# A four-layer graph network on one core: attention's loads by whole groups in two buffers, and one-hot tiles compared part by part

## What was changed

In attention the five loops are written out. Edge rows, spread rows, destination rows and resets are loaded by whole groups of five tiles into two buffers, two groups ahead; the destination row is no longer split by partitions. The gathers take their indices straight from the list, and do so in the last pass too, where the staging copies go. The one-hot tiles are compared by one tensor_tensor per part. The zeroing of spread_v moves from ScalarE's queue (5 stores) to SyncE's (85 stores, between those of blocks). The wait for cleared banks while blocks are built asks for the block that the four steps reach, not for four blocks ahead of the first. The first adjacency column of pass 4 is loaded right behind attention's loads, the others once the MLP's input is made, and the pass starts lot by lot. The layer norm behind pass 2 is opened and closed lot by lot between the products.

```diff
@@ GpSimd
-                def group(g, par, _):
-                    for b in range(GRP):
-                        eng.wait_ge(sem("idx_staged"), g * GRP + (staged + b + 1))
-                        nc.gpsimd.nop(nofuse=True)
-                        eng.wait_ge(sem("rows_turned"), (g + (base - 2)) * GRP + (b + 1))
-                        nc.gpsimd.nop(nofuse=True)
-                        fetch(par, b)
+                for g in range(GR):
                     for b in range(GRP):
+                        if g >= 2:
+                            eng.wait_ge(sem("rows_turned"), (g - 2) * GRP + (b + 1))
+                        at = g % 2 * GRP + b
+                        gather(rows[:, at, 0:d], tab, index[:, g * GRP + b:g * GRP + b + 1]).then_inc(sem(f"rows_landed{at}"), 16)
...
-                def part_gathers(g, part, first):
-                    a, b = PARTS[part]
-                    if not first:
-                        eng.wait_ge(sem("att_u_turned"), (g - 1) * 2 + (part + 1))
-                    nc.gpsimd.tensor_copy(idx[:, a:b], srcT[:, bass.ds(g * GRP + a, b - a)]).then_inc(sem("att_idx_staged"), 1)
-                    eng.wait_ge(sem("att_idx_staged"), g * 2 + (part + 1))
-                    nc.gpsimd.nop(nofuse=True)
-                    for i in range(a, b):
-                        gather(rows[:, i, :], u_table, idx[:, i:i + 1]).then_inc(sem(f"att_rows_landed{i}"), 16)
...
+                for g in range(GR):
+                    for part, (a, b) in enumerate(PARTS):
+                        if g >= 2:
+                            eng.wait_ge(sem("att_u_turned"), (g - 2) * 2 + (part + 1))
+                        for i in range(a, b):
+                            at = g % 2 * GRP + i
+                            gather(rows[:, at, :], u_table, srcT[:, g * GRP + i:g * GRP + i + 1]
+                                   ).then_inc(sem(f"rows_landed{at}"), 16)
@@ SyncE, attention_loads
-                def step(g, first, last):
-                    for part in range(2):
-                        c = g * 2 + (part + 1)
-                        eng.wait_ge(sem("e_turned"), c)
-                        edge_rows(g + 1, part)
-                        eng.wait_ge(sem("att_edges_mixed"), c)
-                        spread_rows(g + 1, part)
-                        if part == 0:
-                            dst_rows(g + 1, 1)
-                        elif not last:
-                            dst_rows(g + 2, 0)
-                        eng.wait_ge(sem("att_max_scanned"), c)
-                        load_keep(3, g + 1, part)
-                        if not first:
-                            sums_out(g - 1, part)
+                def dst_rows(g):
+                    at = g % 2 * GE
+                    eng.dma_start(dst_row[:, at:at + GE], dst_line[:, g * GE:(g + 1) * GE].to_broadcast([128, GE])
+                                  ).then_inc(sem(f"dst_row_landed{g % 2}"), 16)
...
+                for g in range(GR):
+                    more = g + 2 < GR
+                    if more:
+                        eng.wait_ge(sem("e_turned"), g * 2 + 2)
+                        edge_rows(g + 2)
+                    if g:
+                        sums_out(g - 1, 0)
+                    if more:
+                        eng.wait_ge(sem("att_edges_mixed"), g * 2 + 2)
+                        spread_rows(g + 2)
+                        dst_rows(g + 2)
+                        eng.wait_ge(sem("att_max_scanned"), g * 2 + 2)
+                        resets(g + 2)
+                    if g:
+                        sums_out(g - 1, 1)
@@ SyncE, blocks and pass 4
+            wide = spread_v.rearrange("n d -> (n d)")[0:E * D].rearrange("(p n z) -> p n z", p=128, z=GE)
+            eng.wait_ge(sem("zeros_ready"), 1)
             for j in range(NST):
+                for n in range(j * GR // NST, (j + 1) * GR // NST):
+                    eng.dma_start(wide[:, n, :], zeros[:, :]).then_inc(sem("spread_zeroed"), 16)
                 eng.wait_ge(sem("blocks_copied"), (j + 1) * STORE)
...
-            eng.wait_ge(sem("x_new"), 2 * NL)
-            for c in range(NL):
+            load_blocks(4, 0)
+            eng.wait_ge(sem("mlp_input"), NL)
+            for c in range(1, NL):
                 load_blocks(4, c)
@@ TensorE
-                            need_tab[0:1, bass.ds(h * BODY + q * QUAD, 1)], engines=(mybir.EngineType.PE,),
+                            need_tab[0:1, bass.ds(h * BODY + (q * QUAD + QUAD - 1), 1)], engines=(mybir.EngineType.PE,),
...
+                        if k == 4 and n == 0 and i % LOT == 0:
+                            pe.wait_ge(sem("x_new"), NL + i // LOT + 1)
...
-                with nc.tensor.Fori(1, GR - 2, 1) as g:
+                for g in range(1, GR - 2):
                     step(g, False, False)
@@ ScalarE, copy_blocks
-                wide = spread_v.rearrange("n d -> (n d)")[0:E * D].rearrange("(p n z) -> p n z", p=128, z=GE)
-                for n in range(5):
-                    act.dma_start(wide[:, n * 17:(n + 1) * 17, :], zeros[:, None, :].to_broadcast([128, 17, GE])
-                                  ).then_inc(sem("spread_zeroed"), 16)
@@ VectorE
-            done(V.tensor_scalar(need, bcol, float(QUAD), None, ALU.add))
+            done(V.tensor_scalar(need, bcol, 1.0, None, ALU.add))
...
-                    V.tensor_copy(idx[:, at:at + 1], GCN[k][2][:, bass.ds(g * GRP + b, 1)]).then_inc(sem("idx_staged"), 1)
...
                 product_of(LOTS[c], D, residual)
-            for c in range(NL + 4):
-                if c < NL:
-                    norm_open(LOTS[c], tile_of(x))
-                if 1 <= c <= NL:
-                    norm_close(LOTS[c - 1], x[:, :, :], x[:, :, :])
-                    signal("x_new")
...
+                norm_open(LOTS[c], tile_of(x))
+                norm_close(LOTS[c], x[:, :, :], x[:, :, :])
+                signal("x_new")
...
-                def compare_tile(g, i):
-                    return V.tensor_scalar(same[:, i * P:(i + 1) * P], dst_row[:, i * P:(i + 1) * P],
-                                           dstT[:, bass.ds(g * GRP + i, 1)], None, ALU.is_equal)
...
+                def compare(g, part):
+                    a, b = PARTS[part]
+                    at = g % 2 * GE
+                    dve.wait_ge(sem(f"dst_row_landed{g % 2}"), (g // 2 + 1) * 16)
+                    V.tensor_tensor(same[:, a * P:b * P].rearrange("p (t q) -> p t q", q=P),
+                                    dst_row[0:P, at + a * P:at + b * P].rearrange("p (t q) -> p t q", q=P),
+                                    dstT[:, g * GRP + a:g * GRP + b][:, :, None].to_broadcast([P, b - a, P]),
+                                    ALU.is_equal).then_inc(sem("att_same_made"), 1)
```

More of the change, by code:

```diff
@@ L160, in build @@
         rows = carve(P, 2 * GRP * D).rearrange("p (b d) -> p b d", d=D)
[L161 to L164, removed]
+        v_rows = carve(P, 2 * GRP * D).rearrange("p (b d) -> p b d", d=D)
+        e_rows = carve(P, 2 * GRP * D).rearrange("p (b d) -> p b d", d=D)
+        dst_row = own_all[:, 0:2 * GE].bitcast(I32)
         same = carve(P, GE)
@@ L167, in build @@
         start_dst = sb("start_dst", [LB, GRP], I32)
-        start_v = carve(LB, GRP * D).rearrange("p (b d) -> p b d", d=D)
+        start_v = own_all[0:LB, 2 * GE:2 * GE + GRP * D].rearrange("p (b d) -> p b d", d=D)
         first_edge = sb("first_edge", [P, NT], I32)
-        keep = carve(128, (GE + 1) // 2 + 1).bitcast(BF16)
+        KEEP = 2 * ((GE + 1) // 2 + 1)
+        keep = carve(128, KEEP).bitcast(BF16)
         run_s, run_n = carve(D, GE), carve(D, GE)
@@ L204, in build @@
         assert HL == 2
-        hidden = (eT, uT)
+        hidden = tuple(own_all[:, 2200 + h * LOT * P:2200 + (h + 1) * LOT * P] for h in range(HL))
         rel_rows = arena[:, 0:NT * NREL * D].rearrange("p (i d) -> p i d", d=NREL * D)
@@ L244, in build @@
                 fresh = c not in resident
-                h = (0 if resident[0] is None else 1 if resident[1] is None else last_use.index(min(last_use))
-                     ) if fresh else resident.index(c)
+                h = (int(k == 4) if resident == [None, None] else resident.index(None) if None in resident
+                     else last_use.index(min(last_use))) if fresh else resident.index(c)
                 FREED.append(last_use[h] if fresh else None)
@@ L387, in attention_pass @@
                 eng.wait_ge(sem("first_edge_ready"), 1)
-                eng.wait_ge(sem("spread_zeroed"), 16 * 5)
+                eng.wait_ge(sem("spread_zeroed"), 16 * GR)
                 eng.wait_ge(sem("uv_ready"), 1)
@@ L528, in attention_loads, with edge_rows @@
             def attention_loads():
-                def edge_rows(g, part):
-                    a, b = PARTS[part]
+                dst_line = t["dst"].rearrange("(a n) -> a n", a=1)
+                def edge_rows(g):
+                    at = g % 2 * GRP
                     for p, q in ROWS:
```

(147 more changed lines are left out.)

30 lines of the change are left out of this document (5 added, 25 removed).

## The computation

```python
x = _layernorm(x + gcn3(x, ...))          # three graph convolutions: 128 -> 32 -> 64 -> 128
# L1, attention over edges:
u = _lrelu(h @ w1); v = _lrelu(h @ w2)    # per node
x_ij = e_ij @ w3                          # e_ij is edge_attr_128
attn = _edge_softmax(u[src] * (v[dst] + x_ij) / sqrt(32), dst, n)
msg = attn * (_lrelu(h @ w4)[dst] + _lrelu(e_ij @ w5))
out = _layernorm(h @ w6 + segment_sum(msg, dst))
out = _layernorm(out + relu(out @ mlp_w1 + b1) @ mlp_w2 + b2)
x = _layernorm(x + out)
# L2: agg = segment_sum(x[src] * w, dst); batch norm and prelu of agg @ W + b
# L3: relu(segment_sum((x @ weight[rel])[rel_type, src] * norm, dst))
x = _layernorm(x + L3)
```

## Baseline

| what | value |
|---|---|
| median of 3 runs | 2883.79 us |
| the profiled execution's own time | 2883.75 us |
| its span in the profile | 2881.9 us |
| busy over the span: PE, DVE, ACT, POOL | 63%, 53%, 39%, 53% |
| 1100 to 1750 us (attention): busy us of 650: PE, DVE, ACT, POOL | 482.3, 514.2, 428.9, 476.7 |
| the same stretch: granted TensorE clock, DMA share, GB/s | 0.96, 0.77, 199 |
| 2240 to 2880 us (last gather pass): busy us of 640: PE, DVE, ACT, POOL | 270.9, 221.4, 199.7, 495.1 |
| the same stretch: granted clock, DMA share, GB/s | 0.50, 0.44, 103 |
| a load of an adjacency column (3125 KB), issue to landing | 17.0 us |

### Its profile

How to read it: one execution, slowest core, us unless ns; L and a number is a source line. 1 busy time by engine, 2 the same in 40 slices (tenths; PEclk the granted TensorE clock), 3 DMA queues, 4 the chain that set the end, 5 groups by cost and what they waited for, 6 DMA issues and landing times. The chain is left out here.

```text
span 2881.9 us, 43790 instructions
## 1 busy us (share of the span) xinstructions
PE 1819.6 (63%) x8170; PEld 1180.0 (41%) x8171; DVE 1531.7 (53%) x3466; ACT 1111.4 (39%) x2880; POOL 1529.0 (53%) x1280
## 2 busy tenths in 40 slices
PE   1378989766684777777767777465974444444441
PEld 1356666522232555555555555242442222222220
DVE  4269878511013787777777787781042333333334
ACT  0045545400003666666666666210033333333331
POOL 3157754200006777777777777400006878778775
PEclk9589999967796999999999999577975555555555
DMA  3683242696564788777777777306614444444443
GB/s 81 218 289 130 104 90 107 252 384 254 231 274 99 187 201 202 199 202 196 196 201 201 200 201 197 90 0 261 273 42 118 108 105 108 105 108 105 108 104 75
DMA packets 447824, 476.00 MB, mean 165 GB/s; under 512 B 119541, under 2 KB 405115, under 8 KB 442647
## 3 DMA queue, kind: packets, MB, share of 16 engines
q1 hardware_dynamic: 354663, 379.46, 42.9%
q0 software_dynamic: 82144, 68.71, 10.5%
q10 hardware_dynamic: 10960, 27.20, 3.0%
HBM read 312.91 MB, written 161.10 MB: 164 GB/s over the span
## 5 line engine op out<-in xcount | busy, mean ns | idle before, releaser
L348 POOL DMA_INDIRECT big<-rel_table,idx x425 | 513.5, 1208 | 442.9 <-SPq L648 313.7
L348 POOL DMA_INDIRECT big<-u_table,idx x425 | 570.9, 1343 | 226.7 <-POOL idx L408 146.2
L749 PE MATMUL PS<-big,xT 125*128 125x250 f32 x1488 | 357.3, 389 | 103.6 <-ACT PS L1157 78.1
L808 PE MATMUL PS<-ident,big 125*128 125x125 f32 x425 | 182.9, 469 | 356.4 <-ACT big L1008 355.9
L749 PEld LDWEIGHTS PS<-big,xT 125*128 125x128 f32 x1488 | 271.4, 192 | 189.2 <-issue 163.4
L319 POOL TENSOR_TENSOR xT<-xT,tmp 125x1024 f32<-125x1024 f32 x93 | 176.0, 1894 | 234.9 <-DVE xT L1535 234.7
L808 PEld LDWEIGHTS PS<-ident,big 125*128 125x128 f32 x425 | 77.3, 182 | 463.7 <-ACT big L1008 438.6
L1437 DVE COPY idx<-relT 125x1 int32 (+1 forms) x435 | 65.5, 153 | 348.0 <-DMA big<-rel_table,idx 281.0
L1008 ACT ACTIVATE big<-big,weightT 125x128 f32<-125x128 f32 x425 | 159.6, 397 | 227.6 <-DMA big<-rel_table,idx 226.8
L772 PE MATMUL PS<-big,x 125*32 125x500 f32 (+3 forms) x700 | 189.1, 620 | 90.8 <-issue 53.4
L1153 ACT ACTIVATE big<-PS 128x250 f32<-128x250 f32 x316 | 119.8, 380 | 252.4 <-PE PS L749 184.7
(11 more groups left out here) (256 smaller groups left out, 3951.6 us busy)
## 6 DMA issues: line engine op xcount, KB each, us to landing
big<-adj SPq DMA_DIRECT2D x40, 3125.0 KB, 17.0
adj<-big SPq DMA_DIRECT2D x79, 500.0 KB, 2.6
sums<-big SPq DMA_DIRECT2D x85, 336.0 KB
spread_v<-zeros ACTq DMA_DIRECT2D x5, 5312.5 KB, 49.5
sums<-big SPq DMA_DIRECT2D x85, 280.0 KB
sums<-big SPq DMA_DIRECT2D x85, 224.0 KB
big<-in_edge_attr SPq DMA_DIRECT2D x85, 168.0 KB
big<-spread_v SPq DMA_DIRECT2D x85, 168.0 KB
```

Source lines behind the costliest of these rows:

```text
L348: return eng.indirect_dma_start(out=dst_ap, out_offset=None, in_=tab, in_offset=bass.IndirectOffsetOnAxis(ap=index, axis=0))
L749: nc.tensor.matmul(PS[:, bass.ds(cur[r], CB)], hots[:, at * 128:(at + 1) * 128], masks[:, at * CB:(at + 1) * CB], start=False, stop=True, ...
L808: nc.tensor.transpose(bank(part, d, P, (i - a) * P), rows[:, par * GRP + i, 0:d], ident[0:P, 0:P]).then_inc(sem("rows_turned"), 1)
```

## On the chip

New time over old: 0.9221, so faster.

| | before | after |
|---|---|---|
| median | 2883.68 us (4 runs, 2879.90 to 2886.28) | 2657.38 us (4 runs, 2652.69 to 2668.09) |
| ratio | | 0.9221, 95% interval 0.9188 to 0.9255 |
| the profiled execution's own time | 2883.75 us | 2668.09 us |
| its span | 2881.9 us | 2666.3 us |

A forecast was written before the change was run, and what follows sets the result against it. Phases were priced one by one, with no engine full in attention and GpSimd most loaded. Gains of 136 + 50 + 25 + 5 = 216 us gave 2668 us, plus 10 us for code 2678 us; 8 times in 10 between 2605 and 2765 us.

The forecast's parts named there:

- GpSimd's gathers without index copies: Attention: with GpSimd most loaded, dropping its index copies leaves 8.4 us; a group goes from 10.5 to 8.9 us, 136 us less.
- four loads near 8 us: Attention: GpSimd, VectorE, TensorE and DMA engines each near 8 us a group, so 8.9 us was expected, not 8.4.
- No engine is full: Attention before the change: no engine fills the 10.5 us group; GpSimd is the most loaded, VectorE busy for 79%.
- two buffers take that off: Attention: TensorE's and VectorE's waits for edge_attr and dst, 1.7 and 1.6 us a group, come from single buffers; two remove them.
- The comparison, five operations into two: Attention: five compares of 0.328 us become two, about 0.95 us together; VectorE falls from 8.3 to 7.6 us a group.
- Block building: the five zero stores out of ScalarE's stream: Block building: TensorE waits 69.6 us for banks, ScalarE loses 61.4 us to issue; moving the stores to SyncE gives about 50 us.
- Dense pass 4: its first column loaded early and started lot by lot: Before pass 4 TensorE stands 53.4 us; loading the first 3.1 MB early and starting lot by lot gives 25 us.
- The norm folded into pass 2: Pass 2: folding the normalization into it gives 5 us.
- the last gather pass (nothing): Last gather pass: already 1.51 us per gather, so dropping the index staging gives nothing.
- refetching of code: Whole kernel: refetching code of five unrolled loops adds 10 us.

## Looking back

### Why the prediction was nearly right in its sum and wrong on what held attention

The kernel went from 2883.7 to 2657.4 us (ratio 0.9221, 0.9188 to 0.9255). The forecast was 2678 us, from 216 us of gains and 10 us for more code. Its gains of 216 us meet the 215.6 us between the two profiled executions by luck, as the terms missed in opposite directions: attention gave 30 us more than forecast, block building 20 and dense pass 4 with what surrounds it 9 us less.

**Main cause.** Attention gave 166 of the 216 us between the two profiled executions, and it did so because two instruction streams, both full at a little over 10 us a group of 625 edges, were shortened together: GpSimd's (five gathers and two index copies) and SyncE's (18 transfers to issue, from a loop with computed addresses). Attention took 917.1 us before. With only the index copies taken out and GpSimd's loop written out it took 913.1 us and the kernel 2882.7 us, ratio 1.0005, GpSimd then waiting for TensorE and TensorE for rows that SyncE had not yet asked for. With SyncE's loop written out on top of that, and nothing else, attention fell to 817.8 us and the kernel to 2786.2 us (0.9663). With only the index copies put back in the changed kernel, attention took 879.8 us and the kernel 2791.3 us, so SyncE's side alone gave only 37 us. The rest of attention's gain, from 817.8 to 750.7 us, goes with SyncE's 10 transfers in place of 18: in the changed kernel, buffers and lookahead kept, loads cut back into 18 transfers gave 2734.5 us (0.9464), nearly what single buffers and loads by parts gave (2721.0 us, 0.9439). That cut also shortens the rows of a transfer, which is not parted from the number of issues; the DMA engines were less busy with it (share 0.87 against 1.03).

**Attention: GpSimd's gathers without index copies, 10.5 to 8.9 us a group, 136 us.** The direction and the larger part of the size held; the term was too small. Measured: 8.3 us in steady state (24 groups in 200 us) and 166.4 us over the stage. GpSimd's floor was worked out rightly, five gathers at 1.36 us with 0.3 us behind each. The half microsecond added on it, for four loads near 8 us that would crowd each other, did not come: VectorE is busy 187 of 200 us and GpSimd still waits only 3.1.

**The failed step: "No engine is full", and "because a buffer is refilled only once it is read; two buffers take that off".** The prediction put TensorE's and VectorE's waits for edge rows and destinations, 1.7 and 1.6 us a group, down to the single buffers. The waits were real, but it was SyncE that kept the rows late. Its queue waited for other engines in 4.4 of 200 us, and 18 issues with the gaps between them filled 10.15 us a group, while the DMA engines had a share of 0.76. In the kernel before without its index copies, buffers single, writing out SyncE's loop took TensorE's wait for edge rows from 57.1 to 22.1 us in 200 and VectorE's for destinations from 37.1 to 11.1. Two buffers did take TensorE's wait off in the changed kernel with 18 transfers (0.0 us), but a group still took 9.2 us, as with single buffers (9.3), and VectorE waited for destinations as long in both (22.0 and 20.6 us). So while 18 transfers a group had to be issued, two buffers gained nothing that these runs can measure; what they are worth beside 10 transfers, no run shows.

The view that shows this is not the page of the profile, where issuing is not counted as busy, but the queue's own timeline and waits. The Trainium skill, in "Trainium Kernel Development and Optimization", section "Key Constraints", says that issuing from several engines "concurrently only saves the sequencer's issue time". Here that time was a limit by itself; no run spread SyncE's transfers over several engines. Whoever had read from that timeline that 18 issues take 10.15 us of a group's 10.4 would have expected little from the index copies alone.

**The comparison, five operations into two, 8.3 to 7.6 us of VectorE.** The price was right (0.472 us an operation against the 0.479 taken; VectorE is busy 7.8 us a group). It was worth nothing measurable: with tiles compared one by one again in the changed kernel, 2664.2 us, ratio 0.9248 (0.9215 to 0.9282), beside 0.9221.

**Block building: the five zero stores out of ScalarE's stream, 50 us.** The reading fits the traces, the term was mis-sized: 29.6 us came, from the move of the stores and the changed wait together, which no run parts. The trace shows ScalarE's queue issuing four of the five zero stores for 60.9 us before its first copy. Its timeline before, from 99 us:

```profile
95.10 60.91 ACTq L1141 DMA_DIRECT2D spread_v<-zeros  x4
157.65 0.65 ACT L1153 ACTIVATE big<-PS 128x250 f32<-128x250 f32 x2 [60.87 <-issue]
```

By 200 us the changed kernel had built further ahead (TensorE waited 11.9 us for banks up to there, before 54.5), but from 200 to 500 us it waited 29.1 us for them instead of 21.1, and 16.0 instead of 11.9 us for nothing that the profile shows, so part was given back. Why the later pace is slower, the zero stores now beside the block stores or the changed wait, was not tried.

**Dense pass 4: its first column loaded early and started lot by lot, 25 us.** TensorE's stand before it fell from 53.4 us to ten waits of 26.0 us in all, yet the stretch from attention's end to the last gather pass fell by only 16.0 us. The pass starts 29.4 us earlier after attention, but takes 12.4 us longer from its first to its last matmul (153.9 us, before 141.5), as those waits now lie inside it. And TensorE's first matmul for the MLP comes 14.4 us later after attention's last transposition (44.7 us, before 30.3): the first adjacency column, 3.1 MB, is now loaded while the 25 gathers of the edge sums run, and these take 9.6 us from issue to landing where they took 4.0. I had counted the early load as free. That it is what delays them is read from the traces alone; no run has the load put back.

**The norm folded into pass 2 (5 us), the last gather pass (nothing), refetching of code (10 us).** The stretch that holds the first, with the graph convolutions around it, measured -5.0 us, which doesn't show that the norm gave them; the last pass +1.4 us, its gathers 1.51 us apart as before, so dropping the index staging there did nothing, as forecast; for the refetching no trace has a cost: the queues that load instructions have 0.1% of the DMA engines' span each. The Trainium skill, in "Runtime: NRT & Kernel Launch", section "Instruction fetch mechanics", says that kernels prefer full unrolling where possible; here writing out SyncE's loop, beside direct indices, took the kernel from 2882.7 to 2786.2 us, which agrees with the direction. What in the loop cost the time, register work or fetching, the runs don't part.

### What to carry to other kernels

Count the instructions that each queue has to issue in one period, SyncE's too, before a late transfer is put down to its buffer: a queue that waits for no one and still issues late is itself the limit. Where two streams are about equally long, shortening one of them can give nothing, which is no proof that it isn't a cause. An early large load may not be free: here small gathers beside it took 9.6 us to land instead of 4.0.

### What the runs showed of the hardware that was not expected

- Issuing one transfer from SyncE took 0.32 to 0.35 us (medians of five lines, 1300 to 1500 us) in a loop with computed addresses, with gaps of 0.1 to 0.7 us between the rows of its timeline. Written out, the gaps were 0.04 to 0.05 us and the medians 0.35 to 0.54 us. A part of nine transfers went from 5.2 to 4.0 us in the stretches shown, and to 4.6 us over 200 us.
- Four zero stores of 5.3 MB each held ScalarE's stream for 60.9 us, although none of its instructions waits for them.
- GpSimd's gathers took 1.21 us each in the last pass, DMA share 0.44. In attention of the changed kernel most did too (median 1.22 us), but single ones took up to 1.9 us and the mean in 1300 to 1500 us was 1.36 us at a DMA share of 1.03; before, it was 1.38 us at a share of 0.76. What lengthens them was not tried.
